# First graph layer: work behind the aggregation one step later, VectorE's aggregate taken one step behind and first in the step

**Profiler page.** The page is one execution under the profiler, slowest core; times in us unless marked ns, Lnnn a source line. Parts: engine busy times, 40 slices in busy tenths (PEclk is TensorE's granted clock), DMA queues, the critical chain, the costliest instruction groups (busy, mean ns, idle before and its releaser), DMA issues.

```text
span 918.2 us, 24494 instructions
## 1 busy us (share of the span) xinstructions
PE 814.0 (89%) x7496; PEld 735.5 (80%) x7496; DVE 635.3 (69%) x2220; ACT 566.1 (62%) x1304; POOL 485.1 (53%) x696
## 2 busy tenths in 40 slices
PE   1999998999999977889599887989889899999997
PEld 1788886888878865667477687989889799999997
DVE  4558887788787886787477945555654477777773
ACT  1646775777767655667468523646446777777775
POOL 1315787888888665593005677777770242222220
PEclk9989998999999997999899998989989999999999
DMA  9640614245050235677878769868766400101011
GB/s 368 284 184 2 275 48 185 70 173 205 33 225 30 87 113 161 201 236 234 250 209 226 202 230 326 250 200 245 213 200 207 122 2 2 48 2 47 2 48 47
DMA packets 90419, 142.13 MB, mean 155 GB/s; under 512 B 9812, under 2 KB 72788, under 8 KB 88244
## 3 DMA queue, kind: packets, MB, share of 16 engines
q1 hardware_dynamic: 82100, 123.78, 39.9%
q0 software_dynamic: 8192, 16.79, 6.2%
HBM read 105.15 MB, written 29.36 MB: 146 GB/s over the span
## 4 chain that ended last, share of the span: by engine, by line
PE 51%; POOL 19%; DVE 13%; issue 10%; DMA 3%; ACT 2%; SPq 2%; DVEq 0%; POOLq 0%; ACTq 0%
PE ps L1202 12%; POOL work L941 9%; PE ps L784 5%; PE ps L1489 5%; PE ps L800 5%; POOL expert_rows L541 4%; PE ps L1190 3%; PE ps L1212 3%; PE ps L1511 3%; PE ps L1073 3%; PE ps L1499 2%; PE ps L772 2%; DMA x<-in_x 2%; POOL work L1408 1%; PE ps L1505 1%
## 5 line engine op out<-in xcount | busy, mean ns | idle before, releaser
L541 POOL DMA_INDIRECT expert_rows<-work x128 | 135.4, 1058 | 46.1 <-issue 26.2
L941 POOL DMA_INDIRECT work<-expert_out,work x128 | 133.3, 1041 | 43.7 <-issue 37.0
L1489 PE MATMUL ps<-work,adjT 128*128 128x129 f32 x1024 | 134.1, 285 | 13.1 <-DVE work L1293 13.1
L1489 PEld LDWEIGHTS ps<-work,adjT 128*128 128x128 f32 x1024 | 124.9, 198 | 13.1 <-issue 13.1
L1073 PE MATMUL ps<-work,adjT 128*128 128x128 f32 x1024 | 131.7, 285 | 0.0
L1073 PEld LDWEIGHTS ps<-work,adjT 128*128 128x128 f32 x1024 | 126.7, 202 | 0.0
L1202 PE MATMUL ps<-work 128*128 128x128 f32 x1024 | 125.9, 276 | 0.0
L1202 PEld LDWEIGHTS ps<-work 128*128 128x128 f32 x1024 | 120.4, 193 | 0.0
L1127 DVE TENSOR_TENSOR work<-adjT,ws 128x512 f32<-128x512 f32 x128 | 88.3, 691 | 46.0 <-PE ps L1202 45.3
L1174 ACT ACTIVATE work<-ps,btab 128x128 f32<-128x128 f32 x256 | 80.1, 363 | 43.1 <-PE ps L1202 40.3
L812 ACT ACTIVATE adjT<-ps,eb 128x512 f32<-128x512 f32 x92 | 58.2, 684 | 56.7 <-PE ps L784 56.5
(11 more groups left out here) (191 smaller groups left out, 1794.2 us busy)
## 6 DMA issues: line engine op xcount, KB each, us to landing
adjT<-in_adjT SPq DMA_DIRECT2D x65, 512.0 KB, 5.6
adjT<-in_adjT SPq DMA_DIRECT2D x7, 4096.0 KB, 14.0
adjT<-expert_rows SPq DMA_DIRECT2D x46, 256.0 KB, 3.1
expert_out<-work SPq DMA_DIRECT2D x46, 256.0 KB, 3.4
adjT<-in_wr SPq DMA_DIRECT2D x16, 512.0 KB, 3.5
work<-ew SPq DMA_DIRECT2D x46, 128.0 KB
expert_rows<-work SPq DMA_DIRECT2D x18, 256.0 KB, 2.3
out<-x SPq DMA_DIRECT2D x4, 1024.0 KB, 3.8
```

Source lines behind the costliest of these rows:

```text
L541: G.indirect_dma_start(xs_rows, bass.IndirectOffsetOnAxis(slot[:, ring, k, i:i + 1], 0), zhl[:, ring, i, :], None).then_inc(r_scat[phase(t ...
L941: G.indirect_dma_start(yg[:, par, i, k, :], None, y_rows[q], bass.IndirectOffsetOnAxis(places[:, par, i, k:k + 1], 0)).then_inc(c_gath[par ...
L1489: mm = M.matmul(ps[:, t.s % 2, 0:D + 1], adjT[:, p, i, m * P:(m + 1) * P], xn[:, p * TB + m, :], start=(m == 0), stop=(m == TB - 1))
```

**Timings so far.**

| | us |
|---|---|
| median of 3 runs | 918.04 |
| the profiled execution | 920.08 |
| its span | 918.2 |
| PE busy | 814.0 (89%) |
| DVE busy | 635.3 (69%) |
| ACT busy | 566.1 (62%) |
| POOL busy | 485.1 (53%) |
| line 1489, aggregation, PE | 134.1 |

**Task.**

```python
# layer 1: x = x + gnn(layernorm(x), adj, ...)
neighbor_sum = jnp.einsum('bnm,bmd->bnd', adjacency, x)
agg = epsilon * x + neighbor_sum
h = jnp.einsum('bnd,dh->bnh', agg, W1) + b1
h = jax.nn.silu(_rmsnorm(h, rms_weight))
out = jnp.einsum('bnh,hd->bnd', h, W2) + b2
# layer 2, its routing: logits of layernorm(x), the two best of 8 experts
logits = jnp.einsum('bsd,de->bse', xn, Wr) + br
top_vals, top_idx = jax.lax.top_k(logits, K)
```

**Patch.** The aggregation itself keeps lag 9 on TensorE, as does the row sum of the adjacency on ScalarE. Everything behind the aggregation has a lag higher by one, the routing too, and the pipeline has one step more. VectorE's part on an aggregate goes from lag 9, last before the routing, to lag 10, first in the step, with a third wait that guards the single buffer agg_f. The step at which the expert stage begins stays.

```diff
-        R_STATS, R_Z, R_LO, R_LG, R_PICK, R_POS, R_SCAT = 17, 19, 20, 22, 22, 23, 24
+        R_STATS, R_Z, R_LO, R_LG, R_PICK, R_POS, R_SCAT = 18, 20, 21, 23, 23, 24, 25
...
             def emit(tile):
+                if t := tile(10):
+                    if is_tile(t, 0):
+                        split_w1()
+                    dve.wait_ge(s_agg, t.n + 1)
+                    at_least(dve, s_aggt, t.n - 1)
+                    at_least(dve, s_agglo, t.n)
+                    for dst in (agg_f, agg_hl[:, t.s % 2, 0]):
+                        ins = V.scalar_tensor_tensor(dst, xn[:, t.s, 0:D], epsx[:, 0:1], ps[:, t.s % 2, 0:D], ALU.mult, ALU.add)
+                    ins.then_inc(s_aggf, 1)
+                    V.tensor_copy(din[:, t.n:t.n + 1], ps[:, t.s % 2, D:D + 1]).then_inc(s_aggv, 1)
+                    dve.wait_ge(s_aggf, t.n + 1)
+                    V.tensor_tensor(agg_hl[:, t.s % 2, 1], agg_f, agg_hl[:, t.s % 2, 0], ALU.subtract).then_inc(s_agglo, 1)
                 if (t := tile(0)) and t.n >= TB:
...
-                if t := tile(12):
+                if t := tile(13):
                     dve.wait_ge(s_rms, t.n + 1)
...
-                if t := tile(14):
+                if t := tile(15):
                     dve.wait_ge(s_y, t.n + 1)
                     V.tensor_tensor(row(x, t.n), row(x, t.n), ps[:, 6, 0:D], ALU.add).then_inc(s_x, 1)
-                if t := tile(9):
-                    if is_tile(t, 0):
-                        split_w1()
-                    dve.wait_ge(s_agg, t.n + 1)
-                    at_least(dve, s_aggt, t.n - 1)
...
```

More of the change, by code:

```diff
@@ L1394, in emit @@
             def emit(tile):
-                if t := tile(11):
+                if t := tile(12):
                     pool.wait_ge(s_sq, t.n + 1)
@@ L1399, in emit @@
                     G.tensor_scalar(ssA[:, t.s % 4, 1:2], ssA[:, t.s % 4, 0:1], 1.0 / H0, RMS_EPS * WSCALE ** 2, ALU.mult, ALU.add).then_inc(s_pc, 1)
-                    pool.wait_ge(s_pc, pool_count(t, 11))
+                    pool.wait_ge(s_pc, pool_count(t, 12))
                     G.tensor_tensor(rsA[:, t.s % 4, 1:2], ssA[:, t.s % 4, 1:2], mhalf[:, 0:1], ALU.pow).then_inc(s_rms, 1)
@@ L1411, in pool_count @@
             def pool_count(t, lag):
-                if lag == 11:
-                    return t.n + 1 + min(t.n + 11, T) - TB + 1
-                return t.n - TB + 2 + max(0, t.n - 11 + 1)
+                if lag == 12:
+                    return t.n + 1 + min(t.n + 12, T) - TB + 1
+                return t.n - TB + 2 + max(0, t.n - 12 + 1)
             lagged(emit, T, LAG_A)
@@ L1425, in emit @@
             def emit(tile):
-                if t := tile(10):
+                if t := tile(11):
                     act.wait_ge(s_aggt, t.n + 1)
@@ L1506, in emit @@
                     mm.then_inc(s_st, 1)
-                if t := tile(13):
+                if t := tile(14):
                     pe.wait_ge(s_stc, t.n + 1)
```

**Estimate beforehand.** The prediction took TensorE to bound the steady part, losing 22.4 us waiting on VectorE. From 918 us it took 15 us for shorter waits and added 3 us of drain: 906 us, range 897 to 917.

**Outcome.** Slower: a run takes 0.88% more time than it did.

The changed kernel takes 925.55 us (median of 6 runs, 923.83 to 927.31), the kernel before 917.81 us beside it (916.16 to 918.84). The ratio is 1.0088, 95% interval 1.0071 to 1.0105: slower by 7.7 us.

What follows compares the result with a forecast made beforehand.

Steps and rivals of the forecast that it cites:

- TensorE sets the pace: Steady part of the first graph layer, 200 to 250 us: TensorE, busy 47.00 of 50 us, was taken as the limit.
- the 22.4 us that TensorE lost at one line: Line 1499, product with W1: 17 waits for a PSUM bank that VectorE's line 1345 still reads; two thirds expected to go.
- The hold goes, and 15 us with it: VectorE's waits for the same step's aggregation, 31.5 us in 29, vanish; routing starts earlier, saving 15 of TensorE's 22.4 us.
- One more step of drain costs 3 us: Pipeline end: one more step between last aggregation and last routing costs about 3 us, partly filled by the expert stage.
- The way to the other side: GpSimd becomes the new limit through line 475's wait; nothing won, 4 us lost, 922 us; slower by over 0.3%: 0.08.

**Why the prediction was wrong.**

It forecast 906 us (897 to 917) and faster; measured were 925.55 us and slower.

**The main cause.** GpSimd sets the pace of the steady part, before and after. In the kernel before it goes through a group of four steps with no wait, in 19.18 us, while TensorE idles 1.31 us and VectorE 3.7 us. The change put VectorE's aggregate (about 1.05 us) ahead of the layer-norm statistics that GpSimd takes next; GpSimd is now idle 0.30 and 0.32 us ahead of its work on them in each group, where its gaps are otherwise under 0.1 us, one of its scatters takes 1.42 us in place of 1.15 us, and the group takes 19.92 us. With the statistics put back to the head of the step, and the aggregate kept second, the group took 19.19 us again and the kernel 918.4 us (ratio 1.0014, 0.9993 to 1.0034), against a ratio of 1.0088 (1.0071 to 1.0105) for the change as made. Between the fifteenth and the fifty-fifth tile of the product with W1 lie ten groups; the traces need 196.9 us for them before and 204.9 us after. Only the groups from about 155 us on are regular. There seven groups took 134.4 us before, 138.3 us after, and 133.2 us with the statistics back at the head; the three groups ahead took 62.9, 67.1 and 64.0 us, so there too most of the loss came back, but it is more than 0.74 us a group and was not split further.

**"TensorE sets the pace."** This is the step that failed. TensorE was 94% busy from 200 to 250 us, GpSimd 82%, and the 22.4 us that TensorE lost at one line were read as a loss that could be won back by freeing the engine it waited for. In the regular groups they were slack behind GpSimd. The run that shows it left one small instruction per step, and the wait for its result, out of GpSimd's stream in the kernel before and changed nothing on the other engines: 908.71 us, ratio 0.9909 (0.9875 to 0.9942), 18.35 us a group, and TensorE's wait in a group fell from 1.31 to 0.47 us by itself. The Trainium skill's page "Perfetto Trace Analysis", section "Identifying the Most-Contended Engine", goes by the share of busy time, for GpSimd too, and judges TensorE by its FLOPs or by the busy share of its weight loads; by the latter TensorE (42.04 of 50 us) leads GpSimd (41.09). The measurement differs and decides. Summed over the trace, 15.8 us of GpSimd's 19.18 us in a group read as busy; the other 3.4 us are gaps around its instructions, 1.9 us of them ahead of the scatters, and none is a wait for another engine that moving work could take away.

**"The hold goes, and 15 us with it."** The prediction expected VectorE, no longer held until the aggregation ended, to start its routing early and win two thirds of TensorE's 22.4 us of waiting. That term was too large even by its own row: only 8.8 us of it, in 7 waits, lie in the regular part from 155 to 290 us. The hold only changed its name: VectorE's wait for the aggregation fell from 31.5 to 5.3 us, and a wait of 22.2 us for the routing logits, which TensorE makes right behind the aggregation, took its place. Removing that hold as well, by making the logits first, helped little: VectorE then waited for GpSimd 34.2 us in place of 17.5 us, and the kernel took 922.89 us. While GpSimd set the pace, freeing VectorE could not win this gain.

**"One more step of drain costs 3 us."** No run changed the drain alone, but no such cost showed. With the later lags alone, and the aggregate in its old place, the kernel took 914.8 us, ratio 0.9976 (0.9955 to 0.9996), at 19.17 us a group. In that trace the first transposition of the expert stage, whose step was not moved, began at 341.5 us. In the profile of the kernel before, one of its longer runs, it began at 347.1 us; in the trace of the kernel before with the logits made ahead of the aggregation, whose groups take the same 19.19 us, at 345.1 us. The last tile's product with W1 began at 337.0 us with the later lags and at 336.9 us in that other trace, so the small gain shows only as the expert stage begins. Why was not tested.

**The way to the other side.** The prediction gave GpSimd as the strongest danger, at 922 us and with a chance of 0.08 for slower. It was near: it saw that the aggregate would stand ahead of the statistics and that VectorE's wait for GpSimd would grow, and in the timelines that wait went from 0.92 to 1.41 us. But it took this for the harm and called GpSimd a new limit. GpSimd already was the limit, and the harmful wait was GpSimd's for VectorE's statistics, which the prediction did not price.

**What the parts are worth.** The later lags won 0.24%, just clear of the noise. Putting the aggregate first cost the rest, from 0.9976 to 1.0088; about two thirds of that is the statistics' delay (1.0088 against 1.0014), each ratio being uncertain by about 0.002. The last third, with the statistics first but the aggregate still ahead of VectorE's next work, shows mostly before the regular groups begin: the product with W1 reaches its fifteenth tile at 98.8 us against 96.5 us. Its cause was not tested.

**What to carry to other kernels.**

Before moving work in one engine's order, look for the engine whose stream has no wait in a period, even at 82% busy, and put ahead of everything the work that this engine takes next. A large wait on the busiest engine is a gain only if shortening it is not absorbed by another engine: take a little work out of the suspect's stream and see whether the period follows. When one wait is removed, look at the next instruction in the same step that depends on the same producer, since the hold may only move there.

**What the runs showed of the hardware.**

GpSimd's small instructions cost more than they read. Leaving out one of 0.23 to 0.30 us in each step, with the wait for its result by the instruction behind it on the same engine, shortened a step without other waits from 4.42 us to 3.96 us, by 0.46 us. The two scatters of a step have about 0.18 and 0.30 us of idle time ahead of them in all kernels.

GpSimd's instructions take longer beside some of VectorE's. A scatter that mostly reads 0.96 to 1.1 us took 1.42 us once in each group after; the one at 225.97 us began while VectorE was in line 481 (from 225.71 us, 0.68 us, two inputs in SBUF). In the kernel before a scatter took 2.10 us, at 136.59 us, beside the long lines 645 and 646 on VectorE (1.49 us at 135.82 us, 1.23 us at 137.34 us, each of 2048 float32 elements in a partition). Right behind it GpSimd's line 1399, of one element in a partition and otherwise 0.19 us long, took 2.19 us beside VectorE's line 647, which has two inputs in SBUF, and ended 0.05 us after it:

```profile
138.61 2.29 DVE L647 TENSOR_TENSOR ew<-ew_f,ew 128x2048 f16<-128x2048 f32 x1
138.76 2.19 POOL L1399 TENSOR_SCALAR work<-work 128x1 f32<-128x1 f32 x1
```

The Trainium skill's "GPSIMD Engine Reference", section "Specifications", says that GpSimd shares its SBUF interfaces with VectorE and contends with its instructions that have two SBUF inputs or run in a 2-port mode. The 2.19 us agree with it, and so do the 1.42 us, but another scatter beside the same line 481 took only 1.15 us before, and no run here isolates the cause.
